# Three of sixteen softmax halves per pass normalised on VectorE instead of GpSimd in a fused cross-attention block

## The chip, the cores and the metric

One NeuronCore of a Trainium2 chip runs the whole program. The metric is device time in microseconds (us) of one execution, as the median of several executions. Lower is better. Between kernels of this size a difference of 0.2% (5.7 us) is about what can be told from no change.

## The reference

The input is 128 sequences `x` of 128 tokens with 256 features and a context of the same shape. One transformer block is computed in f32, with 16 heads of 16 features and with fake quantisation to 8 bits inside both attentions:

```
def _attn(x, ctx, wq, wk, wv, wo, bo, dq, dk, dv, dw):
    ...
    sim = jnp.einsum('bhid,bhjd->bhij', _fq(q, dq, 128.0, 8), _fq(k, dk, 128.0, 8)) * SCALE
    attn = jax.nn.softmax(sim, axis=-1)
    out = jnp.einsum('bhij,bhjd->bhid', _fq(attn, dw, 0.0, 8), _fq(v, dv, 128.0, 8))
    ...
h1 = _ln(x, ln1_g, ln1_b)
x = _attn(h1, h1, ...) + x
h2 = _ln(x, ln2_g, ln2_b)
x = _attn(h2, context, ...) + x
h3 = _ln(x, ln3_g, ln3_b)
hg = h3 @ ff_w1 + ff_b1
a, g = jnp.split(hg, 2, axis=-1)
x = a * jax.nn.gelu(g, approximate=False) @ ff_w2 + ff_b2 + x
```

What matters here is `_fq(attn, dw, 0.0, 8)`: the softmax, divided by the step `dw` and rounded to a whole number from 0 to 255. The kernel calls this "normalising": exponentials times one over their row sum times one over the step, written as uint8.

## The kernel before, in words

The 128 sequences are 32 groups of four. The kernel is a software pipeline over groups: each pass runs 16 steps. In pass i, steps 0 to 7 hold the first attention of group i and steps 8 to 15 the second attention of group i-1; the projections, transposes and the feed-forward part of up to four groups are spread over the same steps as "jobs" by the table `JOBS` (`ctxT`, `ln2T`, `ln3T`, `ln1T` transposes, `q1` to `v2` projections, `wo1`, `wo2` output projections, `gate`, `up`, `down` feed-forward). A hardware loop makes 28 equal passes (`Fori(3, 31)`); four passes before it and four behind it are written out and are partly empty.

A step handles one *half*: 8 of the 16 heads of one sequence, 128 x 1024 scores. Its path goes through every engine:

- TensorE writes the scores into PSUM `S` (L534);
- VectorE takes the row maxima (`row_max`, L784, `negmax`) and scales them (`max_shift`, L791, `shift`);
- ScalarE exponentiates, head by head, into `ex` in SBUF (`exps`, L619); for some heads it also accumulates the row sums;
- VectorE sums the other heads (`row_sum`, L808, `total`) and inverts (`sum_inverse`, L816, `inv_total`);
- GpSimd normalises (`normalise`, L1001), one instruction for each of 8 heads, into the low bytes of the 16-bit tile `pn`;
- SyncE issues a transposing DMA `pt<-pn` (L374) and TensorE multiplies with the values (`pv`, L550, `O`).

`ex`, `pn`, `pt`, `total` and `inv_total` have two buffers, chosen by the parity of the step. So `exps` of step t waits until step t-2 is normalised, and TensorE issues `pv` of step t-2 at the end of step t.

Each engine runs one instruction stream written in this order, and all waits are in order. On VectorE, in step t, first come the sum and the inverse of step t-1, then LayerNorm statistics (`ln_stats`, L917 and L922), then late jobs of step t-1, then the row maxima of step t+1, the transposes' low parts (`hq_lo`, `hf_lo`, L846), `max_shift`, the casts of the last step's queries and keys (`qb` L833, `km` L835 and L836), and the other jobs. `scores` of step 8 (on TensorE, in step 6) need the casts `qb` that VectorE makes in step 6. The first matmul of the fourth `gate` job (step 7) needs the PSUM bank that ScalarE empties with the first `gelu` (L647), which stands behind `exps` of step 7.

GpSimd's stream is in step t: `normalise` of step t-1; then in step 1 the four small LayerNorm instructions of `ln_rstd` (L1012 to L1017) of layer norm 2, in step 4 those of layer norm 3 and the wide bias addition `xb2 = xa + bias` (L1020), in step 5 those of layer norm 1. `ln_norm` on ScalarE waits for these.

Of the kernel before, what the change touches and what calls it, by code (L numbers as in the profile page):

```python
# [32 lines left out]
P = 128  # L33
# [33 lines left out]
SUM_BEFORE = {8: "ln1T", 14: "v1", 15: "v1"}  # L67
SCORES_LAST = (8, 12, 14)
FIRST_FULL = 3
NL = 3  # L70
# [86 lines left out]
def build(nc, a, out):  # L157
    ctx = ExitStack()
    with ctx:
# [3 lines left out]
        def sem(name):  # L163
            return ctx.enter_context(nc.semaphore(name))
# [70 lines left out]
        max_done = sem("max_done"); shift_done = sem("shift_done"); exp_done = sem("exp_done")  # L235
        total_done = sem("total_done"); inv_done = sem("inv_done"); norm_done = sem("norm_done")
        pt_in = [sem(f"pt_in{r}") for r in range(2)]; o_done = sem("o_done")
# [102 lines left out]
        def _(sp):  # L340
# [26 lines left out]
            def turn(it, t):  # L367
                n, r = it.duo(t), t % 2

                sp.wait_ge(norm_done, n + 1)  # L370
                sp.sem_inc(sp_waited, 1)
                wait(sp, pv_done, n - 1)
                sp.sem_inc(sp_waited, 1)
                sp.dma_start_transpose(pt[:, r, :, :], pn[:, r, :].bitcast(F16)).then_inc(pt_in[r], 16)  # L374
# [220 lines left out]
        def _(act):  # L595
# [14 lines left out]
            def exps(it, t, q):  # L610

                n, r, att = it.duo(t), t % 2, t // 8
                if q == 0:
                    act.wait_ge(shift_done, n + 1)

                    wait(act, norm_done, n - 1)
                for h in range(4 * q, 4 * q + 4):
# [74 lines left out]
        def _(dve):  # L692
# [117 lines left out]
            def sum_inverse(it, t):  # L810
                n, r = it.duo(t), t % 2
                if ACT_SUMS[t] < 2:
                    dve.wait_ge(total_done, total_count(it, t))

                wait(dve, norm_done, n - 1)
                dve.reciprocal(inv_total[:, r, :], total[:, r, :]).then_inc(inv_done, 1)  # L816

            def sums_within(it, t):
# [128 lines left out]
            def body(it):  # L947
                for t in range(STEPS):
                    b1, t1 = it.back(t - 1)
                    if b1.has_duo(t1) and not sums_within(b1, t1):  # L950
                        row_sum(b1, t1)
                        sum_inverse(b1, t1)
                    layer_norms(b1, t1)
                    for j in b1.step_jobs(t1):
# [30 lines left out]
        def _(pool):  # L985
# [6 lines left out]
            def normalise(it, t):  # L992
# [7 lines left out]
                for h in range(8):  # L1000
                    last = pool.tensor_scalar(low[:, h, :, 0], ex[:, r, h * P:(h + 1) * P],  # L1001
                                              inv_total[:, r, h:h + 1], inv_delta[:, 4 * att + 3:4 * att + 4],
                                              ALU.mult, ALU.mult)
                last.then_inc(norm_done, 1)

# [17 lines left out]
            def body(it):  # L1023
                i = it.i
                for t in range(STEPS):
                    b1, t1 = it.back(t - 1)
                    if b1.has_duo(t1):
                        normalise(b1, t1)
# [44 lines left out]
```

## Time and profile before

| | |
|---|---|
| median of 3 runs | 2846.15 us (2845.43 to 2846.72) |
| time of the profiled execution | 2839.08 us |
| span of the profiled execution | 2837.3 us |
| busy: TensorE, VectorE, ScalarE, GpSimd | 91%, 78%, 78%, 80% |
| one pass in the loop | 84.0 us |
| mean granted TensorE clock | 0.967 |

The profile is of one execution. No engine is busy all the time, so the question in each stretch is which engine's stream the others wait for. Times in the rows count from the start of the span. TensorE's busy time is modelled and its matmuls overlap, so distances from start to start say more than durations there.

### The profile page before, as it was taken

How to read it: one execution, taken by the hardware profiler on the slowest of the kernel's cores; microseconds unless marked ns; L12 is line 12 of the kernel's file. 1: busy time of each engine (PE TensorE's matmuls, PEld its weight loads, DVE VectorE, ACT ScalarE, POOL GpSimd, SP SyncE). 2: the span in 40 equal slices, each digit the busy share in tenths (PEclk: the TensorE clock that was granted, in tenths of full speed). 3: DMA queues.
4: the chain of work that ended last, by engine and by line, in shares of the span. 5: the costliest groups of instructions: out<-in, count | busy, mean ns of one | idle time of the engine just before them, and what ended most of it. 6: DMA issues, size and time to landing. Idle time of an engine off the chain costs nothing.

```text
span 2837.3 us, 65784 instructions
## 1 busy us (share of the span) xinstructions
PE 2592.5 (91%) x16476; PEld 1941.1 (68%) x16476; DVE 2203.8 (78%) x4384; ACT 2200.9 (78%) x8062; POOL 2263.9 (80%) x4582
## 2 busy tenths in 40 slices
PE   5669999999999999999999999999999999999888
PEld 4447767777776776776767777767777677767666
DVE  4787778888777888787878887888878788878752
ACT  3578888888888888888888888888888888788751
POOL 2698888988888888888898888888888889888841
PEclk8679999999999999999999999999999999999999
DMA  4243333333333333333333333333333333333311
GB/s 113 56 82 72 72 81 72 75 75 82 68 81 74 74 75 84 77 71 82 72 75 75 80 70 81 73 75 75 85 76 71 81 72 76 75 79 70 68 38 27
DMA packets 617875, 209.88 MB, mean 74 GB/s; under 512 B 548304, under 2 KB 617296, under 8 KB 617296
## 3 DMA queue, kind: packets, MB, share of 16 engines
q1 hardware_dynamic: 612272, 206.65, 34.1%
q14 instruction: 301, 2.47, 0.3%
q10 hardware_dynamic: 5280, 0.41, 0.2%
q8 instruction: 22, 0.36, 0.1%
HBM read 55.99 MB, written 16.78 MB: 26 GB/s over the span
## 4 chain that ended last, share of the span: by engine, by line
POOL 30%; PE 25%; ACT 17%; issue 15%; DVE 9%; DMA 2%; DVEq 0%; POOLq 0%; ACTq 0%; SPq 0%
POOL pn L1001 27%; PE L L453 17%; ACT ex L619 11%; PE L L474 3%; POOL rstd L1015 2%; DVE total L808 2%; PE L L445 2%; ACT hq_hi L634 2%; DMA pt<-pn 2%; DVE bn L917 2%; DVE hq_lo L846 2%; ACT L619 1%; PE O L550 1%; ACT gelu L647 1%; PE S L534 1%
## 5 line engine op out<-in xcount | busy, mean ns | idle before, releaser
L1001 POOL TENSOR_SCALAR pn<-ex,inv_total,inv_delta 128x128 uint8<-128x128 f32 x4096 | 1872.8, 475 | 418.8 <-DVE inv_total L816 399.9
L619 ACT ACTIVATE ex<-S,shift 128x128 f32<-128x128 f32 x4096 | 1301.9, 383 | 333.5 <-POOL pn L1001 303.3
L784 DVE TENSOR_REDUCE negmax<-S 128x8 f32<-128x1024 f32 x512 | 621.2, 1213 | 217.5 <-PE S L534 217.3
L619 ACT ACTIVATION_READ_ACCUMULATOR ex<-S,shift 128x1 f32 x2432 | 556.7, 229 | 44.4 <-issue 44.4
L474 PE MATMUL L<-w,y 128*128 128x256 f32 x2048 | 483.9, 391 | 3.4 <-DVE xb L891 1.7
L453 PE MATMUL L<-hf_hi,w_hi 128*128 128x512 f32 x1024 | 440.3, 430 | 11.8 <-ACT gelu L647 10.7
L474 PEld LDWEIGHTS L<-w,y 128*128 128x128 f32 x2048 | 395.0, 198 | 62.4 <-DVE x L880 5.6
L453 PE MATMUL L<-hf_lo,w_hi 128*128 128x512 f32 x1024 | 405.8, 396 | 0.0
L453 PE MATMUL L<-hf_hi,w_lo 128*128 128x512 f32 x1024 | 405.1, 396 | 0.0
L808 DVE TENSOR_REDUCE total<-ex 128x4 f32<-128x512 f32 (+1 forms) x352 | 272.8, 775 | 83.7 <-ACT ex L619 81.3
L550 PE MATMUL O<-pt,vp 128*32 128x128 f16 x4096 | 214.0, 225 | 97.9 <-DMA pt<-pn 93.9
L550 PEld LDWEIGHTS O<-pt,vp 128*32 128x32 bf16 x4096 | 123.2, 97 | 245.2 <-issue 120.3
L474 PE MATMUL L<-wo,o 128*128 128x256 f32 x1024 | 279.9, 396 | 0.6 <-ACT o L626 0.6
L534 PE MATMUL S<-km,qb 32*128 32x256 bf16 x2048 | 205.5, 278 | 67.6 <-ACT ex L619 42.2
L453 PEld LDWEIGHTS L<-hf_hi,w_hi 128*128 128x128 f32 x1024 | 193.1, 189 | 95.0 <-ACT gelu L647 35.5
L886 DVE SCALAR_TENSOR_TENSOR y<-L,ff_bias,gelu 128x512 f32<-128x512 f32 x256 | 188.2, 744 | 62.0 <-PE L L453 59.5
L453 PEld LDWEIGHTS L<-hf_hi,w_lo 128*128 128x128 f32 x1024 | 193.2, 189 | 47.2
L453 PEld LDWEIGHTS L<-hf_lo,w_hi 128*128 128x128 f32 x1024 | 193.8, 189 | 38.0
L647 ACT ACTIVATE gelu<-L,ff_bias 128x512 f32<-128x512 f32 x256 | 163.4, 686 | 61.3 <-PE L L453 60.4
L791 DVE TENSOR_SCALAR shift<-negmax,score_scale 128x8 f32<-128x8 f32 x512 | 201.4, 393 | 11.6
L474 PEld LDWEIGHTS L<-wo,o 128*128 128x128 f32 x1024 | 182.7, 192 | 31.9 <-issue 1.5
L534 PEld LDWEIGHTS S<-km,qb 32*128 32x128 bf16 x2048 | 59.2, 92 | 175.6 <-ACT ex L619 73.4
(106 smaller groups left out, 4240.8 us busy)
## 6 DMA issues: line engine op xcount, KB each, us to landing
xin<-in_x SPq DMA_DIRECT2D x32, 512.0 KB, 3.8
xr<-in_x SPq DMA_DIRECT2D x32, 512.0 KB, 3.7
xin<-in_ctx SPq DMA_DIRECT2D x32, 512.0 KB, 3.7
out<-xb SPq DMA_DIRECT2D x64, 256.0 KB, 2.2
pt<-pn SPq DMA_TRANSPOSE x512, 3.0
y<-in_ff_w SPq DMA_DIRECT2D x2, 1024.0 KB, 5.9
w<-in_ff_w SPq DMA_DIRECT2D x1, 1024.0 KB, 10.1
ex<-in_a_wq SPq DMA_DIRECT2D x1, 256.0 KB, 3.8
```

The source lines that it names most:

```text
L445: last = pe.transpose(L[it.bank(kind, c)][:, s * P:(s + 1) * P], src[:, s, c * P:(c + 1) * P], ident_f[:, :])
L453: last = pe.matmul(dst, w(x, c), h(y, c), start=n == 0, stop=n == 3 * blocks - 1)
L474: last = pe.matmul(dst, h(c), w(c), start=c == 0, stop=c == blocks - 1)
L534: last = pe.matmul(S[:, p, c * 256:(c + 1) * 256].rearrange("p (h k) -> p h k", h=2), qb[att][rows, c, s * P:(s + 1) * P], km[att][rows, c ...
L550: last = pe.matmul(O[32 * p:32 * p + 32, c * P:(c + 1) * P], vp[att][:, s, par, 4 * c + p, :], pt[:, r, 4 * q + 2 * c + par, :], start=par ...
L619: last = act.activation(ex[:, r, h * P:(h + 1) * P], S[:, 2 * r + q, (h % 4) * P:(h % 4 + 1) * P], ACT.Exp, bias=shift[:, r, h:h + 1], sca ...
L647: act.activation(gelu[:, arg % 4, :], L[bank][:, :], ACT.Gelu, bias=ff_bias[:, FB + arg:FB + arg + 1]).then_inc(emptied[bank], 1)
L784: dve.tensor_reduce(negmax[:, r, :], heads(S[:, 2 * r:2 * r + 2, :].rearrange("p a n -> p (a n)")), AX.X, ALU.max, negate=True).then_inc(m ...
L791: dve.tensor_scalar(shift[:, r, :], negmax[:, r, :], score_scale[:, t // 8:t // 8 + 1], None, ALU.mult).then_inc(shift_done, 1)
L808: dve.tensor_reduce(total[:, r, 0:m], heads(ex[:, r, 0:m * P]), AX.X, ALU.add).then_inc(total_done, 1)
L886: dve.scalar_tensor_tensor(out=y[:, arg, :], in0=L[bank][:, :], scalar=ff_bias[:, arg:arg + 1], in1=gelu[:, arg % 4, :], op0=ALU.add, op1= ...
L1001: last = pool.tensor_scalar(low[:, h, :, 0], ex[:, r, h * P:(h + 1) * P], inv_total[:, r, h:h + 1], inv_delta[:, 4 * att + 3:4 * att + 4], ...
```

## The change

The halves of steps 1, 4 and 5 are normalised on VectorE by one instruction for all 8 heads, right behind the reciprocal of their sums. It computes `(ex * inv_delta) * inv_total`, with `inv_total` spread over each head's 128 columns. The other thirteen of the sixteen halves stay on GpSimd. The semaphore `norm_done` is split in two by the parity of the step, since two engines now increment it. The diff:

```
+DVE_NORM = (1, 4, 5)
...
-                sp.wait_ge(norm_done, n + 1)
+                sp.wait_ge(norm_done[r], unit(it, t) + 1)
...
-                    wait(act, norm_done, n - 1)
+                    wait(act, norm_done[r], unit(it, t))
...
-                wait(dve, norm_done, n - 1)
+                wait(dve, norm_done[r], unit(it, t))
                 dve.reciprocal(inv_total[:, r, :], total[:, r, :]).then_inc(inv_done, 1)
+
+            def normalise(it, t):
+
+                n, r, att = it.duo(t), t % 2, t // 8
+                dve.wait_ge(inv_done, n + 1)
+
+                wait(dve, pt_in[r], unit(it, t) * 16)
+                dve.sem_inc(dve_waited, 1)
+                low = pn[:, r, :].bitcast(U8).rearrange("p (h k b) -> p h k b", k=P, b=2)
+                dve.scalar_tensor_tensor(out=low[:, :, :, 0], in0=heads(ex[:, r, :]),
+                                         scalar=inv_delta[:, 4 * att + 3:4 * att + 4],
+                                         in1=inv_total[:, r, :].unsqueeze(2).to_broadcast([P, 8, P]),
+                                         op0=ALU.mult, op1=ALU.mult).then_inc(norm_done[r], 1)
...
                         sum_inverse(b1, t1)
+                        if t1 in DVE_NORM:
+                            normalise(b1, t1)
...
-                last.then_inc(norm_done, 1)
+                last.then_inc(norm_done[r], 1)
...
-                    if b1.has_duo(t1):
+                    if b1.has_duo(t1) and t1 not in DVE_NORM:
                         normalise(b1, t1)
```

VectorE, in the loop, in its step 6: the sum and the inverse of step 5, the output projection job `wo1` (`xa`), the row maxima of step 7 and the low parts of the transposed third layer norm. Before:

```order
L808 TENSOR_REDUCE total<-ex 128x4 [waits exp_done]
L813 REGISTER_ALU
L816 RECIPROCAL inv_total<-total 128x8 [waits norm_done,total_done]
L869 REGISTER_ALU
L874 TENSOR_TENSOR xa<-L,xr 128x256 [waits xb2_done,xb1_done,job_done]
L784 TENSOR_REDUCE negmax<-S 128x8 [waits exp_done,scores_done]
```

The same place in the changed kernel:

```order
L810 TENSOR_REDUCE total<-ex 128x4 [waits exp_done]
L815 REGISTER_ALU
L818 RECIPROCAL inv_total<-total 128x8 [waits norm_done1,total_done]
L828 SCALAR_TENSOR_TENSOR pn<-ex,inv_delta,inv_total 128x1024 [waits inv_done,pt_in1]
L884 REGISTER_ALU
L889 TENSOR_TENSOR xa<-L,xr 128x256 [waits xb2_done,xb1_done,job_done]
L786 TENSOR_REDUCE negmax<-S 128x8 [waits exp_done,scores_done]
```

One instruction over 128 x 1024 elements now stands between the inverse and `xa`; the same happens in step 2 (ahead of `x2`) and in step 5 (ahead of the statistics `bn<-xin`). All that follows on VectorE is queued behind it.

GpSimd in its steps 4 to 6, behind the small instructions of layer norm 3. Before:

```order
L1017 TENSOR_TENSOR offset<-neg_mean,rstd 128x4 [waits eps_done3]
L1020 TENSOR_TENSOR xb<-xa,bias_row 128x1024 [waits emptied2,emptied1,emptied0]
L1001 TENSOR_SCALAR pn<-ex,inv_total,inv_delta 128x128 [waits inv_done,pt_in0]
L1001 TENSOR_SCALAR pn<-ex,inv_total,inv_delta 128x128 x7
L1012 TENSOR_SCALAR neg_mean<-mv 128x4 [waits mv_done1,norm_x1]
```

And in the changed kernel:

```order
L1034 TENSOR_TENSOR offset<-neg_mean,rstd 128x4 [waits eps_done3]
L1037 TENSOR_TENSOR xb<-xa,bias_row 128x1024 [waits emptied2,emptied1,emptied0]
L1029 TENSOR_SCALAR neg_mean<-mv 128x4 [waits mv_done1,norm_x1]
```

The eight instructions of step 4 are gone from GpSimd, and so are those of step 5 behind the next four small ones, and those of step 1.

## Rows read from the trace of the kernel before

**Rows 1.** The page: busy time of the engines; chain that ended last, by line.

```profile
PE 2592.5 (91%) x16476; PEld 1941.1 (68%) x16476; DVE 2203.8 (78%) x4384; ACT 2200.9 (78%) x8062; POOL 2263.9 (80%) x4582
...
POOL pn L1001 27%; PE L L453 17%; ACT ex L619 11%; PE L L474 3%; POOL rstd L1015 2%; DVE total L808 2%; PE L L445 2%; ACT hq_hi L634 2%; DMA pt<-pn 2%; DVE bn L917 2%; DVE hq_lo L846 2%; ACT L619 1%; PE O L550 1%; ACT gelu L647 1%; PE S L534 1%
```

**Rows 2.** One pass of the loop: busy us of each engine, clock, DMA.

```profile
1618.62:1702.60 83.98, 78.42 (x514) 58.73 (x513) 68.20 (x136) 68.87 (x255) 70.84 (x144) 1.00 0.35 76
```

**Rows 3.** VectorE in order of time, its steps 2 to 6: start, us, what, [idle before].

```profile
1623.26 1.22 DVE L784 TENSOR_REDUCE negmax<-S 128x8 f32<-128x1024 f32 x1 [0.25 <-PE S L534]
...
1626.41 0.69 DVE L859 CAST v<-L 128x512 int8<-128x512 f32 x1 [0.72 <-PE L L453]
...
1636.22 0.22 DVE L791 TENSOR_SCALAR shift<-negmax,score_scale 128x8 f32<-128x8 f32 x1
...
1637.06 0.20 DVE L816 RECIPROCAL inv_total<-total 128x8 f32<-128x8 f32 x1
1637.18 1.39 DVE L917 BATCH_NORM_STATS2 bn<-xin 128x6 f32<-128x256 f32 x4
1638.73 0.38 DVE L922 BATCH_NORM_AGGREGATE mv<-bn 128x2 f32<-128x6 f32 x4 [0.16 <-DVE bn L917]
...
1641.48 0.20 DVE L816 RECIPROCAL inv_total<-total 128x8 f32<-128x8 f32 x1
1641.68 0.42 DVE L874 TENSOR_TENSOR xa<-L,xr 128x256 f32<-128x256 f32 x1
...
1645.62 1.29 DVE L846 TENSOR_TENSOR hf_lo<-L,hf_hi 128x512 fp32r<-128x512 f32 x2 [2.38 <-ACT hf_hi L634]
1646.83 0.43 DVE L791 TENSOR_SCALAR shift<-negmax,score_scale 128x8 f32<-128x8 f32 x1
1647.16 0.77 DVE L833 CAST qb<-q 128x512 bf16<-128x512 int8 x2
```

**Rows 4.** GpSimd in order of time, the same pass.

```profile
1638.00 2.41 POOL L1020 TENSOR_TENSOR xb<-xa,bias_row 128x1024 f32<-128x1024 f32 x1 [0.21 <-issue]
...
1645.92 7.39 POOL L1001 TENSOR_SCALAR pn<-ex,inv_total,inv_delta 128x128 uint8<-128x128 f32 x16
```

**Rows 5.** ScalarE in order of time, the same pass.

```profile
1643.96 1.14 ACT L619 ACTIVATE ex<-S,shift 128x128 f32<-128x128 f32 x4 [1.85 <-POOL pn L1001]
...
1653.48 1.84 ACT L647 ACTIVATE gelu<-L,ff_bias 128x512 f32<-128x512 f32 x3
```

**Rows 6.** TensorE in order of time, the same pass: scores of step 8, gate jobs.

```profile
1647.99 0.40 PE L534 MATMUL S<-km,qb 32*128 32x256 bf16 x4 [1.65 <-DVE qb L833]
...
1653.35 0.40 PE L453 MATMUL L<-hf_lo,w_hi 128*128 128x512 f32 x1
1653.59 0.39 PE L453 MATMUL L<-hf_hi,w_lo 128*128 128x512 f32 x1
1654.22 0.50 PE L453 MATMUL L<-hf_hi,w_hi 128*128 128x512 f32 x1 [0.24 <-ACT gelu L647]
1654.56 0.39 PE L453 MATMUL L<-hf_lo,w_hi 128*128 128x512 f32 x1
```

**Rows 7.** VectorE's groups by shape over the whole span: busy, mean ns.

```profile
L886 DVE SCALAR_TENSOR_TENSOR y<-L,ff_bias,gelu 128x512 f32<-128x512 f32 x256 | 188.2, 744 | 62.0 <-PE L L453 59.5
L846 DVE TENSOR_TENSOR hq_lo<-L,hq_hi 128x512 fp32r<-128x512 f32 x192 | 126.2, 684 | 5.4 <-ACT hq_hi L634 3.4
L770 DVE TENSOR_TENSOR w_lo<-y,w_hi 128x2048 fp32r<-128x2048 f32 x2 | 4.6, 2322 | 0.0
```

**Rows 8.** VectorE beside GpSimd: two rows of VectorE, all of L1001 (min/median/max ns).

```profile
1595.00 1.88 DVE L791 TENSOR_SCALAR shift<-negmax,score_scale 128x8 f32<-128x8 f32 x1
...
91.69 2.40 DVE L770 TENSOR_TENSOR w_lo<-y,w_hi 128x2048 fp32r<-128x2048 f32 x1
...
L1001 POOL TENSOR_SCALAR pn<-ex,inv_total,inv_delta x4096: 439/449/2582, 47.5 to 2773.2; 128x128 uint8<-128x128 f32 x196
```

**Rows 9.** TensorE at the end of the first attention of group 0.

```profile
98.29 0.62 PE L550 MATMUL O<-pt,vp 128*32 128x128 f16 x8 [4.33 <-DMA pt<-pn]
```

More of the change, by code:

```diff
@@ L235, in build @@
         max_done = sem("max_done"); shift_done = sem("shift_done"); exp_done = sem("exp_done")
-        total_done = sem("total_done"); inv_done = sem("inv_done"); norm_done = sem("norm_done")
+        total_done = sem("total_done"); inv_done = sem("inv_done")
+        norm_done = [sem(f"norm_done{r}") for r in range(2)]
         pt_in = [sem(f"pt_in{r}") for r in range(2)]; o_done = sem("o_done")
```

## The prediction

> **What bounds the kernel now.** I read the page first. No engine is busy all the time: TensorE 91%, GpSimd 80%, VectorE and ScalarE 78% each, and the chain that ended last runs through GpSimd's normalisation for 27% of the span, more than through any other line [rows 1]. That makes GpSimd look like the engine to relieve. But a share is an average, so I then cut out one pass of the loop: 83.98 us, GpSimd busy 70.84, VectorE 68.20 [rows 2]. VectorE is only 2.6 us behind the engine that is to be relieved.
>
> Then I followed the engines through the stretch in which the three halves lie, VectorE's steps 2 to 6, about 1622 to 1648 us. Three things are to be seen. First, what GpSimd holds up: `exps` of step 6 starts 1.85 us late, because step 4 is normalised so late [rows 5]; behind it come the high parts `hf_hi`, and VectorE idles 2.38 us for them ahead of `hf_lo` [rows 3]; behind `hf_lo` come the casts `qb`, and TensorE idles 1.65 us for these ahead of the scores of step 8 [rows 6]. Later in the same line `exps` of step 7 and then the first `gelu` are late, so that the fourth gate job starts 0.63 us behind the last matmul of the third, where two such matmuls in a row are 0.24 apart, and the next is another 0.34 behind [rows 6]. Second, where VectorE is free in this stretch: 0.25 and 0.72 us around step 2, and the 2.38 us [rows 3]. Everywhere else its instructions stand shoulder to shoulder. Third, from the fourth gate job on TensorE is nearly continuous until the next pass, so what is won or lost at that job is won or lost for the whole pass.
>
> So the price of the pass is set by a race between two routes to the same point: the route over GpSimd and ScalarE (normalise, exponentials, high parts, gelu), and VectorE's own stream up to `qb`. The change shortens the first and lengthens the second.
>
> **What is removed.** 24 GpSimd instructions per pass, each 449 ns at the median [rows 8], some 11 us with what holds them. At step 4 this lets `exps` of step 6 go as soon as `shift` of step 6 is there, up to 1.85 us earlier, and at step 5 `exps` of step 7 likewise. The first `gelu`, which now starts at 1653.48 [rows 5], need only come 0.5 us earlier, and the fourth gate job no longer waits: worth (0.63 + 0.34) - 2 x 0.23 = 0.51 us per pass. At step 1 the early transposing DMA removes a wait of TensorE, but TensorE then waits for the exponentials of step 3 and for VectorE; I count nothing for it. If GpSimd's earlier end at step 1 had no cover, it would be worth more, but `inv_total` of step 2 stands behind VectorE's cast of the values at 1626.41 [rows 3], which waits for TensorE, so step 2 can't be normalised sooner.
>
> **What is added: the price of the new instruction.** The trace has none like it: two SBUF inputs, a scalar, 1024 elements, bytes written with stride 2. Nearest rows: a two-input instruction takes 684 ns for 512 elements and 2322 for 2048 [rows 7], so 1.066 ns an element, 1.23 us for 1024. The three-operand form costs 744 where the plain one costs 684 [rows 7], 0.06 more: 1.29 us. Bounds: 1.23 from below (no extra for the form), twice the 744 from above, 1.49. Writing int8 costs nothing extra (0.69 for 512, [rows 3]); the stride is unseen. I take 1.29, which is nearest in every part but the stride.
>
> The Trainium skill ("VectorE: DVE Perf Modes", section on the TRN2 errata) gives (N + 151)/0.96 ns for an f32 `tensor_tensor`, which is an estimate of 1.22 us for 1024 elements. The trace's two rows agree to 0.01 us. By it, without the extra for the form, the sum below would gain 0.33 us per pass instead of 0.12 and end at 2832 us.
>
> The insertion costs more than its duration. It waits for its own engine's reciprocal; such a wait leaves 0.16 us idle (`mv<-bn`), while instructions without one start up to 0.08 before the last has ended (reciprocal at 1637.06 for 0.20, statistics at 1637.18) [rows 3]. From the reciprocal's start to what follows it is now 0.20 + 0.16 + 1.29 - 0.08 = 1.57 us, where it was 0.12 in step 5 and 0.20 in step 6 [rows 3], and I take 0.20 in step 2 too.
>
> **What of it is covered.** Step 2: 1.37 us added, against idle 0.25 + 0.72 and the two overlaps of 0.08 that such an idle hides: 1.13. VectorE is 0.24 us late at 1626.41. Step 5: + 1.45, late 1.69. Step 6: + 1.37, late 3.06. Then comes the cover: 2.38 + 0.08 us of idle ahead of `hf_lo` [rows 3]. It is there only because `hf_hi` was late, and `hf_hi` is now early. So `hf_lo` is 0.60 late. One thing comes back: `shift` of step 7 takes 0.43 us beside GpSimd's instructions, and 0.22 where none of them is in the way [rows 3]; steps 4 and 5 are gone from GpSimd, step 6 hasn't begun, so - 0.21. `qb` ends 0.39 us late, and the scores of step 8, the output job and the gates with it.
>
> **Sum.** 0.51 won at the fourth gate job, 0.39 lost ahead of it: 0.12 us per pass. Times 29 (28 loop passes and about one more of those written out): 3.5 us. In the first passes VectorE has fewer jobs and the normalisation is the bound: at 98.29 us TensorE waits 4.33 us for a transposed half [rows 9]. An earlier step 5 brings `exps` of step 7 and this half forward; I take these 4.3 us for all the first passes together. Sum 7.8 us against the profiled execution's 2839.08: 2831. The median of the runs is 7.1 us above that execution, so 2838 us for the median.
>
> **Contention.** When VectorE ran the two-input `w_lo` for 2.40 us at 91.69, one GpSimd instruction next to it took 2582 ns instead of 449; and when GpSimd runs a wide addition (2.41 us, [rows 4]), a `shift` of VectorE takes 1.88 us instead of 0.22 [rows 3, 8]. The two shut each other out. The new instruction of step 4 would start at 1637.06 + 0.20 + 0.16 + 0.24 = 1637.66; the wide `xb2` starts at 1638.00 [rows 4]. If VectorE is first, `xb2` begins 0.9 us late and nothing waits for it.
>
> The Trainium skill ("GPSIMD Engine Reference", section Specifications) says the same of its own accord: GpSimd's SBUF interface is shared with VectorE, with contention for instructions "in a 2-port perf mode or with two SBUF inputs". The trace agrees, 2582 ns against 449. By this rule alone the change could cost, as in the second rival below; were it not so, that rival would fall away and the sum would stay.
>
> **The rivals.**
> *VectorE becomes the bound (slower).* Every 0.1 us by which the new instruction and its wait are dearer makes `qb` 0.3 us later, three times each pass. It breaks even at 1.33 us without the first passes' gain and at 1.38 with it. At the upper bound of 1.49 a pass is 0.48 us longer: 29 x 0.48 - 4.3 = + 9.6, 2856 us. For it: the bare sum lies just 0.04 us from the edge. Against it: I left out smaller gains on VectorE, since its other instructions no longer meet GpSimd's there.
> *Collision with `xb2` (slower).* If the new instruction comes 0.34 us later than worked out, GpSimd's addition goes first and VectorE stands until 1640.41, 2.75 us in every pass: 29 x (2.75 - 0.12) - 4.3 = + 72, 2918 us. For it: the 1.88 us of rows 8. Against it: the 0.34 us, and that `xb2` would itself be later with a late VectorE.
> *Nothing to tell.* The two routes end within 0.2 us of each other: 2841 to 2851 us.
> *VectorE's lateness is covered.* If an insertion costs only about 1 us (an instruction cheaper than any two-input row), step 2 is covered, `hf_lo` comes 2.46 - 2.08 = 0.38 and `qb` 0.59 us early, and TensorE's 1.65 us ahead of the scores shrink as well: 29 x (0.51 + 0.59) + 4.3 = 36 less, 2810 us. Against it: no two-input row runs faster.
>
> **How the numbers follow.** Forecast, a small gain with 2838 as its time (2826 to 2841): 0.40. Nothing to tell: 0.22. VectorE becomes the bound: 0.25. Collision: 0.05. Covered: 0.08. Faster by over 0.2% is the forecast and the last rival, 0.48, less some of the forecast's edge: 0.46. Within 0.2%: 0.25. Slower: 0.29. The range leaves out the collision, reaches just past the last rival and takes in an instruction at and a little above its upper bound: 2808 to 2868.
>
> **What would show it.** Right: the new rows at 1.25 to 1.35 us; no idle time of ScalarE ahead of `exps` of step 6 put down to GpSimd; `hf_lo` on VectorE without idle time; TensorE still idle 1.5 to 2 us for `qb`; the fourth gate job right behind the third; passes of about 83.8 us. Wrong: new rows of 1.4 us or more, or a new row of 3 us or more in step 5 next to `xb2`; or idle time of TensorE for `qb` well above 2 us. What would make the forecast wrong most easily is the price of the new instruction with its wait, since it counts three times.

## The result: 3.8% slower, almost all of it where VectorE's loop lies in its program

The changed kernel takes **2953.14 us** (median of 4 runs, 2949.30 to 2961.18) against 2846.43 us before on the same chip (2845.43 to 2849.91): ratio 1.0378, 95% interval 1.0359 to 1.0397. Forecast were 2838 us, between 2808 and 2868. The profiled execution took 2951.22 us, its span 2949.4.

A pass of the loop, from VectorE's one branch back to its next, is now 88.12 us (mean of 27) where it was 83.84. 27 times 4.28 is 116 us: the loss is in the loop, in every pass. This is the row of one pass that answers to [rows 2].

```profile
1673.37:1761.50 88.13, 80.28 (x514) 59.78 (x513) 71.03 (x139) 68.68 (x252) 60.72 (x120) 0.98 0.33 72
```

GpSimd fell from 70.84 to 60.72 us a pass, VectorE rose by 2.8, TensorE by 1.9 with the same matmuls, and its clock is 0.98 for the pass where it was 1.00.

**The stretch that the prediction spoke of.** VectorE in order of time, steps 5 to 8, to be held against [rows 3]:

```profile
1702.75 0.20 DVE L818 RECIPROCAL inv_total<-total 128x8 f32<-128x8 f32 x1
1703.20 1.29 DVE L828 SCALAR_TENSOR_TENSOR pn<-ex,inv_delta,inv_total 128x1024 uint8<-128x1024 f32 x1 [0.25 <-DVE inv_total L818]
...
1706.25 0.40 DVE L906 TENSOR_TENSOR xb<-L,xb 128x256 f32<-128x256 f32 x1
...
1709.26 1.29 DVE L828 SCALAR_TENSOR_TENSOR pn<-ex,inv_delta,inv_total 128x1024 uint8<-128x1024 f32 x1 [0.19 <-DVE inv_total L818]
1710.47 0.42 DVE L889 TENSOR_TENSOR xa<-L,xr 128x256 f32<-128x256 f32 x1
...
1711.93 1.28 DVE L861 TENSOR_TENSOR hf_lo<-L,hf_hi 128x512 fp32r<-128x512 f32 x2
1713.13 0.22 DVE L793 TENSOR_SCALAR shift<-negmax,score_scale 128x8 f32<-128x8 f32 x1
```

The new instruction takes 1.29 us, `hf_lo` no longer waits, `shift` is back at 0.22: as worked out. What was not worked out stands in TensorE's rows of the same time. It waits for VectorE twice ahead of the scores of step 8, once for the PSUM bank that down 2's addition empties and once for that of wo1 0's:

```profile
1706.71 1.13 PE L476 MATMUL L<-wo,o 128*128 128x256 f32 x4 [1.41 <-DVE xb L906]
...
1710.94 3.72 PE L476 MATMUL L<-w,y 128*128 128x256 f32 x16 [1.41 <-DVE xa L889]
```

**The turn of the pass.** The larger loss lies where nothing was changed. VectorE behind its branch back (the branch itself is issued while the casts `vp` run); `x` is the addition of wo2 2. First the changed kernel, then its list of waits (us in total, times, longest):

```profile
1673.53 2.56 DVE L881 CAST vp<-v 128x256 bf16<-128x256 int8 x2
1678.98 0.42 DVE L895 TENSOR_TENSOR x<-L,xb 128x256 f32<-128x256 f32 x1 [2.89 <-issue]
```

```profile
DVE x L895 <- issue: 78.2, 27, 3.1
...
PE L L447 <- DVE x L895: 88.4, 30, 3.4
...
PE L L476 <- DVE xb L906: 40.9, 32, 1.4
PE L L476 <- DVE xa L889: 40.4, 29, 1.4
```

"issue" is a wait for nothing that the profile shows, and it comes 27 times, once for each branch back. TensorE needs the bank that `x` empties, for a transposition of the next group. In the kernel before the same wait is 29.2 us for 30 times. What comes behind it is the second part of the price. First TensorE behind the stall; then a stretch with the granted clock in it (the third number from the end, where 1.00 is 2.4 GHz); then TensorE at that place before:

```profile
1679.46 0.66 PE L447 MATMUL L<-ident_f,xin 128*128 128x128 f32 x4 [3.16 <-DVE x L895]
1679.95 5.31 PE L476 MATMUL L<-w,y 128*128 128x256 f32 x16
```

```profile
1680.30:1683.70 3.40, 3.40 (x10) 2.68 (x9) 3.24 (x9) 3.40 (x19) 0.92 (x3) 0.52 0.76 182
```

```profile
1615.31 0.66 PE L445 MATMUL L<-ident_f,xin 128*128 128x128 f32 x4 [1.15 <-DVE x L880]
1615.81 3.62 PE L474 MATMUL L<-w,y 128*128 128x256 f32 x16
```

TensorE stood for 3.16 us instead of 1.15; then its clock fell to the lower of its two levels, 1.2 GHz, for 3.4 us, and down's sixteen matmuls took 5.31 us instead of 3.62. That is 2.01 + 1.69 = 3.7 of the 4.28 us a pass. The clock fell in 22 of the 27 passes. A pass in which it did not fall there has the stall alone and is 1.6 us shorter than the one above:

```profile
618.22:704.76 86.54, 78.53 (x514) 58.58 (x513) 70.63 (x139) 68.69 (x252) 60.99 (x120) 1.00 0.34 74
```

The clock falls in the kernel before too, in 15 of its 27 passes and for the same 3.4 us, but some 20 us behind the branch. There it costs nothing: the mean pass is 83.82 us with a fall and 83.86 without, since TensorE would have waited for `qb` later in the pass. So it is not the fall as such that is new, but its place.

### The profile page after: what moved, and what is told of

Same layout as the page of the kernel before. It is cut to its first block, busy times and chain, and to the rows that moved or that the text cites. A ratio compares the mean times of both kernels' runs of the same rounds, so it can differ in the third digit from the quotient of the medians.

```text
span 2949.4 us, 65140 instructions
## 1 busy us (share of the span) xinstructions
PE 2616.3 (89%) x16476; PEld 1949.0 (66%) x16476; DVE 2290.1 (78%) x4480; ACT 2197.8 (75%) x8062; POOL 1951.0 (66%) x3814
## 3 DMA queue, kind: packets, MB, share of 16 engines
q14 instruction: 300, 2.46, 0.3%
## 4 chain that ended last, share of the span: by engine, by line
PE 36%; issue 18%; DVE 16%; ACT 14%; POOL 12%; DVEq 1%; DMA 1%; ACTq 0%; POOLq 0%; SPq 0%
PE L L455 18%; PE L L476 12%; POOL pn L1018 12%; ACT ex L621 10%; DVE negmax L786 3%; DVE total L810 3%; DVE bn L932 2%; PE O L552 2%; PE S L536 2%; PE L L447 2%; ACT hq_hi L636 1%; ACT L621 1%; DVE inv_total L818 1%; DVE y L901 1%; DVE hq_lo L861 1%
## 5 line engine op out<-in xcount | busy, mean ns | idle before, releaser
L1018 POOL TENSOR_SCALAR pn<-ex,inv_total,inv_delta 128x128 uint8<-128x128 f32 x3328 | 1519.0, 479 | 841.7 <-DVE inv_total L818 837.8
L621 ACT ACTIVATION_READ_ACCUMULATOR ex<-S,shift 128x1 f32 x2432 | 586.7, 241 | 45.3 <-issue 45.3
L476 PE MATMUL L<-w,y 128*128 128x256 f32 x2048 | 510.7, 407 | 43.8 <-DVE xa L889 40.4
L476 PEld LDWEIGHTS L<-w,y 128*128 128x128 f32 x2048 | 411.2, 206 | 116.2 <-DVE xa L889 47.2
L649 ACT ACTIVATE gelu<-L,ff_bias 128x512 f32<-128x512 f32 x256 | 169.5, 687 | 122.5 <-PE L L455 122.1
L793 DVE TENSOR_SCALAR shift<-negmax,score_scale 128x8 f32<-128x8 f32 x512 | 183.1, 358 | 11.7
```

The source lines that it names most:

```text
L476: last = pe.matmul(dst, h(c), w(c), start=c == 0, stop=c == blocks - 1)
L621: last = act.activation(ex[:, r, h * P:(h + 1) * P], S[:, 2 * r + q, (h % 4) * P:(h % 4 + 1) * P], ACT.Exp, bias=shift[:, r, h:h + 1], sca ...
L649: act.activation(gelu[:, arg % 4, :], L[bank][:, :], ACT.Gelu, bias=ff_bias[:, FB + arg:FB + arg + 1]).then_inc(emptied[bank], 1)
L793: dve.tensor_scalar(shift[:, r, :], negmax[:, r, :], score_scale[:, t // 8:t // 8 + 1], None, ALU.mult).then_inc(shift_done, 1)
```

## The experiments

The first question was why VectorE stalls at its branch. The changed kernel has 315 instructions of VectorE in the loop body instead of 307, and 18 more ahead of the loop. The trace has packets of 8192 B on a queue of the kind "instruction", and two pairs of them stand behind each branch back. So the theory was one of position: the instructions come in blocks, and a boundary lies two instructions behind the loop's start. The position is moved with increments of a semaphore that nobody waits for, in front of the loop.

All ratios are to the kernel before on the same chip; it took 2838 to 2839 us beside the experiments and 2846 beside the changed kernel.

### Moving the loop, changed kernel and kernel before

The edit, in each with its own count (here eight):

```
+            for _ in range(8):
+                dve.sem_inc(dve_waited, 1)
             run(dve, body)
```

**Changed kernel, eight.** 

> The changed kernel with eight semaphore increments on VectorE ahead of the hardware loop and nothing else (some 0.05 us each, once). They only move VectorE's loop body by eight instructions in its program. Theory A (position): VectorE's sequencer waits for a block of instructions; the boundary of one lies two instructions behind the loop's first, so the branch back is followed by two fetches in a row (packets of the instruction queue of 8192 B at 1674.1 and 1674.4 and again at 1676.8 and 1677.0 us) and the wait of 2.3 us at x after each of 27 branches; moved by eight, one block holds the start, the second fetch is ahead of need and TensorE's 3.16 us wait for x falls to the 0.9 us of before: some 2.0 to 2.3 us a pass less, 28 x 2.15 = 60, so about 2893 us (2883 to 2903). Theory B (the longer body, 315 instructions against 307, whatever its position): the wait at x stays and the time is 2953 within 5. Theory C (contention of the new instruction with GpSimd): the same 2953.

**Kernel before, eighteen.** 

> The kernel before with eighteen semaphore increments on VectorE ahead of the loop: its body (307 instructions, no new instruction in it) then starts where the changed kernel's does. Theory A: the wait of 2.3 us at x behind each branch back appears in it, TensorE waits for x about 2 us longer in each of 28 passes, and the time is 2846 + 1 + 28 x 2.0 = 2903 us (2890 to 2910). Theory B (length of the body): no such wait, 2847 us.

**Kernel before, twenty-six.** 

> The kernel before with twenty-six increments: its body starts six instructions behind the boundary instead of twenty ahead of it, and lies in two blocks instead of three. Theory A: no wait at x beyond the 0.7 us that the branch shows now; if the first fetch goes too, the idle 0.86 us of VectorE ahead of x shrinks, and the time is 2825 to 2848, 2846 if TensorE ends last there. Theory B: 2847.

**Changed kernel, two.** 

> The changed kernel with two increments ahead of the loop. If the boundary lies between the second and the third instruction of the body, as the gap in the trace has it, two are enough: the loop starts on the boundary and the time is that with eight increments, 2827 us (2822 to 2838). If the boundary is somewhat further on, the wait stays and it is 2950.

| kernel, increments | loop starts | us | ratio (95%) |
|---|---|---|---|
| before, 18 | 2 ahead of a boundary | 2969.67 | 1.0451 (1.0432 to 1.0469) |
| changed, 0 | 2 ahead | 2953.14 | 1.0378 (1.0359 to 1.0397) |
| before, 0 | 20 ahead | 2838.76 | 1 |
| before, 26 | 6 behind | 2823.64 | 0.9945 (0.9928 to 0.9962) |
| changed, 8 | 6 behind | 2826.94 | 0.9957 (0.9946 to 0.9969) |
| changed, 2 | on it | 2820.56 | 0.9933 (0.9917 to 0.9948) |

Eighteen semaphore increments, with no new instruction in the loop, make the kernel before 131 us slower. Eight make the changed kernel faster than the kernel before. The theory of a longer body falls, and so does contention as the cause. My figures were too small both ways (2903 and 2893 forecast), since they left out TensorE's clock and the first of the two fetches; the other two (2825 to 2848 for twenty-six, 2822 to 2838 for two) missed by 1.4 us each, on the fast side. The stall is the same in the kernel before with eighteen (VectorE's `x`, first line), and it is gone in the changed kernel with two:

```profile
1688.57 0.42 DVE L880 TENSOR_TENSOR x<-L,xb 128x256 f32<-128x256 f32 x1 [2.98 <-issue]
```

```profile
1605.61 0.41 DVE L895 TENSOR_TENSOR x<-L,xb 128x256 f32<-128x256 f32 x1
```

The instruction queue's packets over the whole span (packets, MB, share) of the changed kernel, and of the same with two increments:

```profile
q14 instruction: 300, 2.46, 0.3%
```

```profile
q14 instruction: 165, 1.35, 0.2%
```

135 packets less is five for each of the 27 branches. The kernel before has 301, with twenty-six increments 166. Five packets a pass remain in the version with two increments, and one of each pair behind the branch is among them; it is the other one that goes. So the account that fits is this: with the start at or behind the boundary the body lies in two blocks and VectorE fetches nothing at the branch; with the start ahead of it, it lies in three, and each branch back fetches. The Trainium skill ("Runtime: NRT & Kernel Launch", section "Instruction fetch mechanics") says that instructions come in 16 KiB blocks of 256, that most engines hold two, and that a branch to a place outside these waits for a fetch. The runs agree: the kernel before moved by 256, below, keeps its pass of 83.9 us.

The distance from the loop's start to the next boundary sets the price. VectorE's instructions, those of its sequencer included, show both fetches (medians over the passes). On the boundary, the first instruction of the body starts 0.29 us behind the branch; ahead of it, 2.8 to 3.0 us behind. Most of that hides behind the casts `vp`, which end at 2.4, but not all: `x` starts 0.7 us later in the kernel before (at 3.03) than in the same kernel moved onto the boundary (2.33). The second fetch stops VectorE right behind the last instruction ahead of the boundary. With two instructions to run first it stands for about 2.3 us there; with twenty it stands for 0.45 us, right behind the twentieth, in every pass. That is this row of the kernel before, which is 0.09 idle on the boundary:

```profile
1618.77 1.41 DVE L917 BATCH_NORM_STATS2 bn<-xa 128x6 f32<-128x256 f32 x4 [0.45 <-issue]
```

So the kernel before pays for its position as well, 0.5 us a pass and 14 us in all (2838.5 against 2824.8 on the boundary).

That queue serves every engine, so the packets alone don't name VectorE; the moves of VectorE's loop do, and the stop at the very instruction.

### What the change does at an equal position

**Kernel before, moved by one block (256 increments at VectorE's start).** 

> The kernel before with 256 semaphore increments at VectorE's start, ahead of its wait for the parameters: one block of instructions (two packets of 8192 B) is 256 instructions, so its loop starts twenty instructions ahead of a boundary as it did. The increments take 0.1 us each, 25.6 us, of which some 11 lie in VectorE's idle time there (its row of the first copy waits 11.4 us for a transfer): about 14 us more, once, so 2839 + 14 = 2853 us (2848 to 2860). It is the other half of the pair with the next.

**Changed kernel, moved by 238 to the same place.** 

> The changed kernel with 238 increments at the same place: its loop then starts at the very place in a block at which that of the kernel before does, twenty ahead of a boundary, and the increments cost what they cost in the other of the pair within 2 us. The difference of the two is what the change does by itself, which the prediction put at 8 us less. Theory A (position was all of the loss): no wait at x beyond the kernel before's, 2845 us (2835 to 2858), that is between 17 less, the difference where both loops start two ahead of a boundary, and 4 more, that where both start six behind one. Theory F (the new instruction costs by itself, and the good position of the run with eight increments only hid that): over 2870.

**Changed kernel with an empty list of steps (`DVE_NORM = ()`).** 

> The changed kernel with no step in the list: GpSimd makes all sixteen halves, and of the change only the semaphore by half is left (VectorE's program is as long as before, and its loop starts where it did). Every theory has this one at the time before within 5 us, 2839; if it is slower by more, the waits by half cost something themselves.

Measured: 2852.20 us (2847.34 to 2853.86) and 2855.82 us (2853.96 to 2858.18), ratios 1.0044 and 1.0057, whose intervals (1.0030 to 1.0057, 1.0044 to 1.0071) overlap. With the empty list 2837.46 us, 0.9996 (0.9987 to 1.0005): the semaphores by half cost nothing. So **the change by itself is worth nothing that shows, + 3.6 us**, and about 103 of the 107 us are position. The other equal positions of the table and of the next section bear this out where no long stall is: 3.3 us more six behind a boundary, 4.2 us less on it (2820.56 against 2824.76). With both two ahead the changed kernel has the smaller ratio (1.0378 against 1.0451); there the clock is low for 160 us of the loop before and for 95 us in the changed kernel. TensorE's main waits in the pair (us in total, times, longest), kernel before first:

```profile
PE O L550 <- DMA pt<-pn: 94.5, 43, 5.6
PE S L534 <- ACT ex L619: 41.5, 42, 3.6
...
PE S L534 <- DVE qb L835: 26.7, 16, 2.7
```

```profile
PE S L536 <- ACT ex L621: 85.9, 73, 3.9
PE L L476 <- DVE xb L908: 41.0, 32, 1.4
PE L L476 <- DVE xa L891: 34.8, 29, 1.2
PE O L552 <- DMA pt<-pn: 28.3, 19, 8.5
PE L L447 <- DVE x L897: 26.9, 30, 2.6
PE S L536 <- DVE qb L850: 7.3, 2, 3.7
```

66 us of waits for transposes and 19 for `qb` went; 44 for exponentials and 76 for the two banks came. The change wins at two places and pays at three others. In the loop TensorE's waits grow by 25 us, and its busy time falls by 16 (2137 us to 2121, with the same matmuls), as the clock falls in 16 passes of the kernel before and in none of the changed kernel. That leaves 9 us there, 0.32 a pass.

### Which half wins and which pays

The edit in each is the list, with the increments that put the loop on the boundary (fourteen with one half in the list, eight with two); the base is the kernel before with twenty.

```
-DVE_NORM = (1, 4, 5)
+DVE_NORM = (4,)
```

**Base.** 

> The kernel before with twenty increments ahead of VectorE's loop, which then starts on the boundary itself, as that of the changed kernel with two increments. It is the base for the three that follow, each with its loop on the boundary. With twenty-six it took 2823.6 us; 2821 to 2826 if a start anywhere on the good side is the same.

**Step 1 alone.** 

> Only the half of step 1 on VectorE; fourteen increments put the loop on the boundary. In the kernel before GpSimd works without a break from the turn of the pass to step 4, and TensorE waits 2.1 to 2.4 us in each pass there for a transpose. Theory G (this half is what pays): that wait falls to the 1.2 us that the changed kernel has in its place, for the exponentials, and VectorE's 1.3 us there hold up nobody: 28 x 1.2 = 34 us less than the kernel with twenty increments, 2790 (2785 to 2810). Theory H (no half is worth anything by itself, something else follows at once behind the wait): within 5 us of it, 2818 to 2828.

**Step 4 alone.** 

> Only the half of step 4 on VectorE, loop on the boundary. The new instruction stands ahead of down 2's addition, which empties the PSUM bank for which TensorE waited 1.40 us a pass. If that wait is this instruction's and nothing is won for it: up to 28 x 1.4 = 39 us more than the kernel with twenty increments, 2862 (2840 to 2865); if VectorE's idle 1.75 us ahead of wo1 0's addition takes the lateness up and TensorE makes it good in its later wait: within 5 us of it.

**Step 5 alone.** 

> Only the half of step 5 on VectorE, loop on the boundary. VectorE is idle for 1.75 us right there (it waits for wo1 0), so the instruction of 1.29 us fits: no wait of TensorE for the bank that wo1 0's addition empties, GpSimd is free 3.4 us earlier ahead of qb's neighbour halves, and the time is that of the kernel with twenty increments or up to 10 us less, 2813 to 2825. If the bank wait of 1.21 us at down 3 appears nevertheless: up to 34 us more.

**Steps 1 and 4.** 

> The halves of steps 1 and 4 on VectorE, loop on the boundary. By the waits of TensorE in one pass: the half of step 4 alone removed the 1.61 us for qb and 0.25 for gelu and brought 0.34 for the bank of down 2; that of step 1 alone turned the 2.31 us for a transpose into 1.26 for the exponentials. Theory I (the two meet): what the half of step 1 wins, TensorE waits longer for down 2's bank, as in the changed kernel (1.40 us), and the time is that of step 4 alone, 2790 us (2783 to 2800). Rival J (they add): 28 x 1.05 = 29 less, 2761.

**Steps 4 and 5.** 

> The halves of steps 4 and 5 on VectorE. Theory K (the half of step 5 keeps the bank of wo1 0 from TensorE while VectorE is still late from step 4): the wait of 1.2 us at down 3 appears, and the time is 2790 + 28 x 1.2 = 2824 us (2810 to 2830), that of all three. Rival L (step 5 costs only what it cost alone, 14): 2804.

| steps on VectorE | us | ratio (95%) |
|---|---|---|
| none (base) | 2824.76 | 0.9952 (0.9935 to 0.9969) |
| 1 | 2825.37 | 0.9952 (0.9936 to 0.9969) |
| 4 | 2790.60 | 0.9827 (0.9802 to 0.9853) |
| 5 | 2839.09 | 1.0005 (0.9995 to 1.0015) |
| 1, 4 | 2783.48 | 0.9812 (0.9795 to 0.9828) |
| 4, 5 | 2832.95 | 0.9978 (0.9969 to 0.9988) |
| 1, 4, 5 (as changed) | 2820.56 | 0.9933 (0.9917 to 0.9948) |

I had all three single halves wrong: step 1 was to give 34 us and gives none, step 4 was to cost up to 39 and gives 34, step 5 was to be free and costs 14. (Theory H for step 1 stands.) TensorE's waits in one pass show how. The base (of its 27 passes the 11 without a fall of the clock have this wait for `qb`; in the 16 with one TensorE comes 1.6 us later by itself and does not wait):

```profile
1623.55 0.41 PE L550 MATMUL O<-pt,vp 128*32 128x128 f16 x8 [2.31 <-DMA pt<-pn]
1640.04 0.39 PE L534 MATMUL S<-km,qb 32*128 32x256 bf16 x4 [1.61 <-DVE qb L833]
```

With step 1 alone TensorE's wait for transposes falls from 102.3 us over the whole run to 29.0, and comes back in two others, which were 42.0 and 24.5 in the base:

```profile
PE S L536 <- ACT ex L621: 80.3, 74, 3.9
PE S L536 <- DVE qb L848: 54.6, 31, 3.7
```

What is left is 0.3 us a pass (83.01 in the passes without a fall of the clock, 83.34 in the base), and in 11 passes of the profiled execution the clock now falls some 36 us behind the branch, where it costs 1.06 us each.

Step 4 alone, and then steps 1 and 4:

```profile
1605.96 0.41 PE L552 MATMUL O<-pt,vp 128*32 128x128 f16 x8 [2.26 <-DMA pt<-pn]
1615.17 1.13 PE L476 MATMUL L<-wo,o 128*128 128x256 f32 x4 [0.34 <-DVE xb L906]
```

```profile
1597.48 0.40 PE L536 MATMUL S<-km,qb 32*128 32x256 bf16 x4 [1.06 <-ACT ex L621]
1607.60 1.13 PE L476 MATMUL L<-wo,o 128*128 128x256 f32 x4 [1.40 <-DVE xb L906]
```

With step 4 alone the wait for `qb` is gone from the pass: one insertion fits in the idle time ahead of `hf_lo`, so `hf_lo` and `qb` come early. For it TensorE waits 0.34 us for down 2's bank, and a pass is 81.87 us (median) where it was 83.32. That would be 41 us in 28 passes; three passes of the profiled execution, with a fall of the clock, took 84.5. The four runs lie between 2781 and 2796. With step 1 as well, TensorE comes to down 2's bank about 1 us sooner and waits there 1.06 us longer. What the half of step 1 wins, it gives back at that bank; theory I holds (a pass is 81.92 us at the median). The 7 us between the two times are no gain that shows: their intervals overlap. Beside step 4 the half of step 5 brings the wait for wo1 0's bank, here in steps 4 and 5:

```profile
1642.51 0.70 PE L476 MATMUL L<-w,y 128*128 128x256 f32 x2 [1.21 <-DVE xa L889]
```

Steps 4 and 5 are 42 us slower than step 4 alone, 3 us beyond the range of theory K (2810 to 2830). The wait of 1.2 us is there as theory K has it, but not in every pass: it adds up to 16.1 us in 18 times. The clock falls in 21 of the 27 passes, some 20 us behind the branch, and then TensorE comes to this bank about 1.6 us later by itself and waits little or not at all. Passes of both kinds are longer than the 81.87 us of step 4 alone (83.3 us without a fall, 83.8 with one), so VectorE's lateness at that bank sets at least 1.4 us of a pass either way.

Step 5 alone costs 14 us by contention. GpSimd normalises the half of step 4 just when VectorE runs the new instruction on that of step 5. GpSimd in the base, then VectorE and GpSimd with step 5 alone:

```profile
1632.42 3.48 POOL L1003 TENSOR_SCALAR pn<-ex,inv_total,inv_delta 128x128 uint8<-128x128 f32 x8
```

```profile
1639.96 1.30 DVE L828 SCALAR_TENSOR_TENSOR pn<-ex,inv_delta,inv_total 128x1024 uint8<-128x1024 f32 x1 [0.25 <-DVE inv_total L818]
```

```profile
1637.97 4.46 POOL L1020 TENSOR_SCALAR pn<-ex,inv_total,inv_delta 128x128 uint8<-128x128 f32 x8
```

The half that holds up `exps` of step 6, `hf_hi` and so `qb` takes 0.98 us longer. It does so in the passes at large (3.49 and 4.50 us at the median), `exps` of step 6 start 0.9 us later in the pass and the scores of step 8 0.7, and a pass is 83.79 us (median) instead of 83.32. The chain that the change was to shorten is made longer by the change's own instruction, as long as step 4 stays on GpSimd.

### The new instruction behind the bank

If the bank is the toll, the instruction should stand behind the addition that empties it:

```
-                        if t1 in DVE_NORM:
-                            normalise(b1, t1)
                     layer_norms(b1, t1)
                     for j in b1.step_jobs(t1):
                         if late(b1, t1, *j):
                             job(b1, *j)
+                    if b1.has_duo(t1) and t1 in DVE_NORM:
+                        normalise(b1, t1)
```

**All three halves, eight increments.** 

> The same with the eight increments, and the new instruction moved behind the residual jobs of its step (down 2 in step 5, wo1 0 in step 6), which empty the PSUM banks for which TensorE waited 1.41 us each in a pass. Against the kernel with eight increments alone: if these two waits are the other half of the loss (theory D), both go and the time falls by up to 2 x 1.4 x 28 = 79 us, less what the later halves cost at the transposes; I expect 45 to 75 less. Rival E: the halves are later by the 0.4 to 0.7 us of a residual job and its wait, qb and the scores behind them get later by as much, and the time stays within 10 us of the kernel with eight increments alone.

**Step 4.** 

> The half of step 4 alone, with the new instruction behind the addition of down 2 instead of ahead of it. TensorE's 0.34 us for that bank go: 28 x 0.34 = 10 less, 2781 us (2775 to 2790). Rival: the half is 0.7 us later, its transpose too, and the time stays at 2790 or rises by up to 10.

**Steps 1 and 4.** 

> The halves of steps 1 and 4, each behind the residual job of its step. If theory I holds, the bank wait was where the gain of step 1 went, and with it gone that gain shows: 2781 less up to 29, 2755 us (2750 to 2775). If the lateness only moves on to the next thing on VectorE (the addition of wo1 0, hf_lo, qb), it is 2781 to 2790.

The loop starts on the boundary in the last two (thirteen and seven increments).

| moved behind the bank | us | ratio (95%) | with the old order |
|---|---|---|---|
| 1, 4, 5 (eight increments) | 2818.49 | 0.9924 (0.9907 to 0.9940) | 2826.94 |
| 4 | 2807.44 | 0.9890 (0.9873 to 0.9906) | 2790.60 |
| 1, 4 | 2795.65 | 0.9852 (0.9835 to 0.9868) | 2783.48 |

All three halves gain 8 us, not 45 to 75 (rival E stands); the other two lose 17 and 12, and both end outside every range that I gave. TensorE's waits for down 2's bank are all but gone in each, and something else has taken their place. With all three halves the wait for wo1 0's bank stays (38.3 us in 28 times) and that for `qb` is back (21.6 in 27). With steps 1 and 4 the lateness moves on to wo1 0's bank (1.34 us a pass). With step 4 alone the new instruction runs into GpSimd's wide addition `xb2`. VectorE, then GpSimd, in that version:

```profile
1294.77 2.42 DVE L828 SCALAR_TENSOR_TENSOR pn<-ex,inv_delta,inv_total 128x1024 uint8<-128x1024 f32 x1
```

```profile
1293.72 2.38 POOL L1039 TENSOR_TENSOR xb<-xa,bias_row 128x1024 f32<-128x1024 f32 x1 [0.22 <-issue]
```

It starts 1.05 us behind `xb2` and ends at 1297.19, 1.09 us behind `xb2`'s end, where it takes 1.29 by itself: next to nothing of it was done beside `xb2`. Over the kernel it takes 2162 ns at the median instead of 1287. The lateness reaches TensorE at wo1 0's bank: it waits there 10.3 us in 8 times, up to 1.4 us each. In 20 passes the clock falls some 20 us behind the branch instead, and TensorE comes to that bank late by itself. Passes of both kinds (82.7 us without a fall, 83.0 with one) are about 1 us longer than the 81.87 of the old order. That is the prediction's rival, the collision: where the instruction comes first, as in the old order, `xb2` pays (3.04 us on average in the changed kernel instead of 2.39) and nobody waits for it; where it comes second, VectorE pays, and has nothing to spare ahead of that bank.

### The fastest version without its increments

**Steps 1 and 4, no increments.** 

> The halves of steps 1 and 4 on VectorE and no increments: its loop starts eight instructions ahead of the block boundary and lies in three blocks. If only what stands behind the boundary waits for the second fetch, x and xb (among the first eight) are in time and TensorE's wait at ctxT stays near the 1.15 us of the kernel before; the row maximum behind them is late by up to 2 us: between 0.5 and 2 us a pass more than with the loop on the boundary, 2783 + 28 x (0.5 to 2) = 2797 to 2839 us. If any boundary near the start costs what two ahead did (4.9 us a pass): 2920.

Measured: 2827.21 us, 0.9965 (0.9952 to 0.9977), 44 us more than on the boundary. `x` and `xb` are in time, the row maximum behind them stands, VectorE in order of time:

```profile
1608.79 0.42 DVE L895 TENSOR_TENSOR x<-L,xb 128x256 f32<-128x256 f32 x1 [0.54 <-PE L L447]
1609.13 0.41 DVE L906 TENSOR_TENSOR xb<-L,xb 128x256 f32<-128x256 f32 x1
1611.05 1.22 DVE L786 TENSOR_REDUCE negmax<-S 128x8 f32<-128x1024 f32 x1 [1.50 <-issue]
```

`xb` is the eighth instruction of the body, its sequencer's counted, and the ninth waits: it is what stands behind the boundary that waits for the second fetch. At 2783.48 us, 1.9% under the kernel before, the halves of steps 1 and 4 with the loop on a boundary are the fastest version of this study.

## Why the prediction was wrong, point by point

**The size of the miss.** 2838 forecast, 2953 measured, outside the range. About 103 us of it are the loop's position, of which the prediction has not a word. The step that failed is "What is added: the price of the new instruction": the change adds instructions to VectorE ahead of and in the loop, and I costed them by their duration and their wait only, with their effect on the rest of the program at nothing. That put the loop's start from twenty instructions ahead of a boundary to two, which by itself costs the kernel before 131 us. The rival that made it slower at such a size, the collision with `xb2` (2918 us), is not the mechanism here: the new instruction went first at 1703.20, as forecast, and `xb2` took 3.09 us beside it. It is real, though, as the version of step 4 behind the bank shows.

**What held.** The new instruction: 1.29 forecast, 1.29 at the median of 96. The wait for its own reciprocal: 0.16 forecast, 0.19 to 0.25. No idle of ScalarE for GpSimd ahead of `exps` of step 6 (it waits 0.66 us for `shift` instead); `hf_lo` without idle; `shift` at 0.22; gate jobs 0.23 to 0.24 us apart, matmul by matmul, from the first gate job's second matmul to the fourth's last. Two other signs failed: TensorE idle 1.5 to 2 us for `qb` (none), and passes of 83.8 us (88.12, and 84.21 at an equal position).

**A second step failed, in the sum: "What of it is covered".** It followed VectorE's lateness through to `hf_lo` and let it reach TensorE there, as a longer wait for `qb`: 0.39 us lost. But VectorE's stream has two other exits on the way, the additions of down 2 and wo1 0, which empty banks. TensorE waited there 1.2 to 1.4 us each (76 us in the pair at an equal position), and its wait for `qb`, forecast at 1.5 to 2 us, all but vanished (7.3 us in 2 times) since TensorE came to it that much later. The 1.65 us that the prediction started from stand in 12 of the 27 loop passes of the kernel before, those without a fall of the clock; one pass was read and taken for all. Where the sum had a gain of 0.12 us a pass, the pair has 83.89 before and 84.21 after, a loss of 0.32.

**The half that was counted at nothing.** "At step 1 ... I count nothing for it" is borne out for the half of step 1 alone (0.6 us), and its reason too: the wait for the transposed half became one for the exponentials and one for VectorE's `qb`.

**The term for the first passes.** The 4.3 us were taken from one wait for a transposed half; that wait is 3.79 us in the changed kernel, where it was 4.33. VectorE's first branch back comes 0.6 us earlier (353.6 us instead of 354.2). Another 2.9 us come at the other end, from the last branch to the end of the span (216.5 us instead of 219.4), where the sum had nothing. That the total is near 4.3 is luck.

**The method, used on one half, comes near the gain.** This is worked out with the result known. By the same rows one insertion of 1.45 us meets 2.46 us of cover, so that `qb` is about 1 us early and the gate job gives 0.51: 29 x 1.5 = 44 us. Measured for step 4 alone, on the boundary: 34. The forecast summed three halves and never asked what each is worth.

**The break-even.** The rival "VectorE becomes the bound" named the right engine, and the change at an equal position (+ 3.6 us) lies between its + 9.6 and the forecast's - 7.8. But it made the bound depend on the new instruction's price, and that price was right; it was the two banks that cost, as far as these waits show.

## What to carry to other kernels

A loop that an engine runs by a branch back has a position in the engine's program as well as a length, and here 307 instructions were enough for that to decide: before trusting any comparison of two such kernels, look for idle time put down to "issue" just behind the branch, and shift the loop by a few instructions to see whether the difference stays. A wait that is gone from a list may only have moved behind a fall of the clock, so compare the passes with and without one before multiplying a wait by the number of passes. When work moves to an engine, list everything that leaves its stream behind the insertion, the emptied PSUM banks above all, and not only the item that was waited for before; and cost each moved piece alone, since here one of three gave all of the gain and another took it back.

## What the runs showed of the hardware that was not expected

- A hardware loop of 307 VectorE instructions has passes of 83.2 to 83.3 us on or just behind a block boundary, 83.8 twenty instructions ahead of one and 88.5 two ahead (means of 27 passes of the kernel before): 131 us of 2839 for eighteen semaphore increments. VectorE stops right behind the instruction that is the last ahead of the boundary, the second, the eighth or the twentieth of the body.
- A large part of that price is TensorE's clock: in 22 of the changed kernel's 27 passes the stand of 3.2 us is followed by 3.4 us at 1.2 GHz, which makes sixteen matmuls 1.69 us longer. The same fall of 3.4 us costs nothing at another place in the pass (83.82 us with it and 83.86 without, in the kernel before).
- A two-input instruction of VectorE over 1024 elements and GpSimd's work take turns, and the first to start keeps its pace: 1.29 us and 3.04 (for 2.39) when VectorE is first, 2.42 and 2.38 when GpSimd's wide addition is; beside GpSimd's short instructions VectorE keeps its 1.30 us and GpSimd's eight take 4.46 instead of 3.48.
